# Half of the routed second layer as 16-bit products in a modulated mixture-of-experts block

### Which function is being tuned?

```python
def _L0_ffn_ref(x, rW, rb, W1, b1, W2, b2, sW1, sb1, sW2, sb2):
    ...
    gates = xf @ rW + rb
    topk_vals, topk_idx = jax.lax.top_k(gates, TOP_K)
    topk_probs = jax.nn.softmax(topk_vals, axis=-1)
    ...
    h = _gelu(jnp.einsum('td,edh->eth', xf, W1) + b1[:, None, :])
    y = jnp.einsum('eth,ehd->etd', h, W2) + b2[:, None, :]
    moe = jnp.einsum('te,etd->td', w, y)
    return (shared + moe).reshape(B, L, D)
...
x = x + gb * _L0_ffn_ref(h, ...)
```

### What was edited?

The last two of the four 128-row parts of the routed second layer become three 16-bit products each, like the first layer. For that ScalarE writes, ahead of the loop, a copy of the second layer's weights times 64 into the memory of the first layer's raw weights: half of it in 32 bits, half as a 16-bit high part, after VectorE has made that expert's first-layer low halves. VectorE adds the 16-bit low part. In the loop VectorE splits half of each tile's activations, 256 of 512 columns, into a 16-bit high and low part. The routing weights are divided by 64 (and multiplied back where the shares of the biases are made).

```diff
+SPLIT = 2
+WHOLE = (HC - SPLIT) * P
...
+        w2s = w1_raw[:]
+        w2s16 = w1_raw[:].bitcast(F16)
+        w2_now16 = gd[:].bitcast(F16).rearrange("p s k t -> p s (k t)")
+        hs16 = sb("hs16", [P, UNROLL, 2, SPLIT * P], F16)
...
+            def second_high(e):
+                act.wait_ge(wlo_done, e + 1)
+                s.activation(w2s[:, NS + e, 0:WHOLE], w2_raw[:, NS + e, 0:WHOLE], ACT.Copy, scale=WSCALE)
+                s.activation(w2s16[:, NS + e, 2 * WHOLE:2 * WHOLE + SPLIT * P], w2_raw[:, NS + e, WHOLE:H], ACT.Copy,
+                             scale=WSCALE).then_inc(w2hi_done, 1)
...
                 if u - FRONT_UNITS < NE:
                     weights_high(u - FRONT_UNITS)
+                if u - (BEFORE - NE) >= 0:
+                    second_high(u - (BEFORE - NE))
...
-                step(ts(wgt[:, 0, i4], wgt[:, 1, i4], 1.0, None, ALU.add))
+                step(ts(wgt[:, 0, i4], wgt[:, 1, i4], 1.0, WSCALE, ALU.add, ALU.mult))
...
+            def second_low(e):
+                dve.wait_ge(w2hi_done, e + 1)
+                hi = slice(2 * WHOLE, 2 * WHOLE + SPLIT * P)
+                stt(w2s16[:, NS + e, hi.stop:2 * H], w2_raw[:, NS + e, WHOLE:H], WSCALE, w2s16[:, NS + e, hi],
+                    ALU.mult, ALU.subtract).then_inc(w2lo_done, 1)
...
-                step(tt(share[:].rearrange("p i (k e) -> p i k e", k=TOPK), pick[:, i4, :, :],
-                        rows[:].bitcast(F32)[:, i4, :, WEIGHT:WEIGHT + 1].to_broadcast([P, QT, TOPK, NE]), ALU.mult))
+                step(stt(share[:].rearrange("p i (k e) -> p i k e", k=TOPK), pick[:, i4, :, :], WSCALE,
+                         rows[:].bitcast(F32)[:, i4, :, WEIGHT:WEIGHT + 1].to_broadcast([P, QT, TOPK, NE]), ALU.mult, ALU.mult))
...
+            for e in range(NE):
+                second_low(e)
             dve.wait_ge(tiles_done, 2)
             dve.wait_ge(wlo_done, NE)
+            dve.wait_ge(w2lo_done, NE)
...
-                v.tensor_copy(w2_now[:, n % 2, :], w2_raw[:, bass.ds(e + NS, 1), :]).then_inc(r_second, 1)
+                v.tensor_copy(w2_now[:, n % 2, :], w2s[:, bass.ds(e + NS, 1), :]).then_inc(r_second, 1)
+
+            def split_high(t, k):
+                n = k % UNROLL
+                dve.wait_ge(r_act, t + (k + 1))
+                if from_tile(t, k, UNROLL):
+                    dve.wait_ge(r_down, t + (k + 1 - UNROLL))
+                v.tensor_copy(hs16[:, n, 0, :], hs[:, n, WHOLE:H]).then_inc(r_hshi, 1)
+
+            def split_low(t, k):
+                n = k % UNROLL
+                dve.wait_ge(r_hshi, t + (k + 1))
+                tt(hs16[:, n, 1, :], hs[:, n, WHOLE:H], hs16[:, n, 0, :], ALU.subtract).then_inc(r_hslo, 1)
...
                 if inside(t, k - 1):
+                    split_high(t, k - 1)
                     take_second(t, k - 1, experts[k])
+                    split_low(t, k - 1)
...
-                for ch in range(HC):
+                for ch in range(HC - SPLIT):
                     c128 = slice(ch * P, ch * P + P)
-                    last = mm(o, hs[:, n, c128], w2_now[:, n % 2, c128], start=ch == 0, stop=ch == HC - 1)
+                    mm(o, hs[:, n, c128], w2_now[:, n % 2, c128], start=ch == 0, stop=False)
+                pe.wait_ge(r_hslo, t + (k + 1))
+                for ch in range(SPLIT):
+                    c128 = slice(ch * P, ch * P + P)
+                    high, low = (w2_now16[:, n % 2, 2 * WHOLE + (half * SPLIT + ch) * P:2 * WHOLE + (half * SPLIT + ch + 1) * P]
+                                 for half in range(2))
+                    mm(o, hs16[:, n, 0, c128], high, start=False, stop=False)
+                    mm(o, hs16[:, n, 0, c128], low, start=False, stop=False)
+                    last = mm(o, hs16[:, n, 1, c128], high, start=False, stop=ch == SPLIT - 1)
                 last.then_inc(r_down, 1)
```

More of the change, by code:

```diff
@@ L198, in program @@
         whi_done, wlo_done, b2_done = sem("whi_done"), sem("wlo_done"), sem("b2_done")
+        w2hi_done, w2lo_done = sem("w2hi_done"), sem("w2lo_done")
+        r_hshi, r_hslo = sem("r_hshi"), sem("r_hslo")
         share_done, shareT_turned, shareT_done = sem("share_done"), sem("shareT_turned"), sem("shareT_done")
```

### Where does the old version spend its time?

The page is one execution under the profiler, slowest core; times in us unless marked ns, Lnnn a source line. Parts: engine busy times, 40 slices in busy tenths (PEclk is TensorE's granted clock), DMA queues, the critical chain, the costliest instruction groups (busy, mean ns, idle before and its releaser), DMA issues.

```text
span 197.0 us, 5077 instructions
## 1 busy us (share of the span) xinstructions
PE 164.0 (83%) x1356; PEld 122.6 (62%) x1356; DVE 140.4 (71%) x597; ACT 108.9 (55%) x296; POOL 124.6 (63%) x166
## 2 busy tenths in 40 slices
PE   0540844686859999999998999999999999989992
PEld 0220634564535455544433999999999999984691
DVE  2999999999999680889960876586677658520264
ACT  2192223444832645378644888888788888855100
POOL 3625467875555887787987577876777777772000
PEclk9999997579996999999999999999999999999998
DMA  6947996011001221111124422322222232000784
GB/s 182 338 176 220 340 397 221 20 46 39 2 27 57 67 82 41 57 41 54 53 84 122 98 71 80 84 73 76 79 74 62 60 76 67 29 21 4 234 268 138
DMA packets 22528, 20.99 MB, mean 107 GB/s; under 512 B 3112, under 2 KB 17756, under 8 KB 22514
## 3 DMA queue, kind: packets, MB, share of 16 engines
q1 hardware_dynamic: 17568, 14.76, 25.2%
q0 software_dynamic: 2272, 4.24, 6.5%
q10 hardware_dynamic: 2674, 1.83, 3.1%
HBM read 13.87 MB, written 6.35 MB: 103 GB/s over the span
## 4 chain that ended last, share of the span: by engine, by line
PE 63%; DVE 24%; issue 4%; POOL 4%; ACT 2%; DMA 1%; DVEq 0%; POOLq 0%
PE psY L1255 10%; PE psG L1255 9%; PE psY L1134 7%; PE psA L1134 5%; PE psU L1115 3%; DVE h L794 3%; PE psU L1117 3%; PE psU L1116 3%; PE psU L1241 2%; PE psU L1242 2%; PE psU L1243 2%; DVE xh L788 2%; DVE pq L766 2%; POOL expert_rows L428 2%; DVE stats L667 2%
## 5 line engine op out<-in xcount | busy, mean ns | idle before, releaser
L482 POOL DMA_INDIRECT expert_results<-pq,to_row x39 | 38.6, 991 | 17.7 <-issue 11.2
L428 POOL DMA_INDIRECT expert_rows<-rows,pos x32 | 37.4, 1170 | 10.5 <-issue 9.0
L544 ACT ACTIVATE hs<-psU,par 128x512 f32<-128x512 f32 x32 | 21.8, 687 | 19.9 <-PE psU L1117 19.9
L600 ACT ACTIVATE hs<-psU,b_now 128x128 f32<-128x128 f32 x80 | 22.7, 368 | 6.0 <-PE psU L1243 5.4
L1001 DVE COPY gs<-w1hl 128x1024 f16 x39 | 17.4, 447 | 11.6 <-issue 11.4
L1076 PE MATMUL psA<-CTga,gd 128*128 128x128 f32 x64 | 12.5, 355 | 12.5 <-POOL gd L393 10.7
L1255 PE MATMUL psY<-gd,hs 128*128 128x128 f32 x160 | 22.2, 281 | 0.0
L1134 PE MATMUL psY<-hs,w_raw 128*128 128x512 f32 x42 | 21.6, 603 | 0.0
L1255 PE MATMUL psG<-gd,hs 128*128 128x128 f32 x152 | 21.0, 281 | 0.0
L1010 DVE COPY gd<-w_raw 128x512 f32 x39 | 18.7, 481 | 2.0 <-PE psG L1255 1.0
L1076 PEld LDWEIGHTS psA<-CTga,gd 128*128 128x128 f32 x64 | 10.6, 250 | 14.7 <-POOL gd L393 13.7
(11 more groups left out here) (249 smaller groups left out, 451.1 us busy)
## 6 DMA issues: line engine op xcount, KB each, us to landing
w_raw<-in_w SPq DMA_DIRECT2D x20, 256.0 KB, 6.7
xg<-expert_rows SPq DMA_DIRECT2D x39, 65.0 KB, 1.9
mtab<-modulation SPq DMA_DIRECT2D x8, 256.0 KB, 5.0
w_raw<-expert_results SPq DMA_DIRECT2D x8, 256.0 KB, 5.2
x_sb<-in_x SPq DMA_DIRECT2D x4, 256.0 KB, 5.4
rows<-rows SPq DMA_DIRECT2D x8, 128.0 KB, 2.2
out<-w_raw ACTq DMA_DIRECT2D x8, 128.0 KB, 1.9
expert_results<-pq,to_row POOLq DMA_INDIRECT x39
```

The source lines that it names most:

```text
L428: g.indirect_dma_start(rows_dram, bass.IndirectOffsetOnAxis(ap=pos[:, n:n + 1], axis=0), rows[:, i, k, :], None).then_inc(s_sent[q >= EARL ...
L482: g.indirect_dma_start(back_dram, bass.IndirectOffsetOnAxis(ap=to_row[:, n:n + 1], axis=0), yg[:, n, :], None, bounds_check=T * TOPK - 1, ...
L544: s.activation(hs[:, u % 4, :], sharedU[u % 2][:], ACT.Gelu, bias=p_("b1")[:, r:r + 1], scale=1.0 / WSCALE).then_inc(act_done, 1)
L600: last = s.activation(hs[:, n, ch * P:ch * P + P], routedU[n][:, ch * P:ch * P + P], ACT.Gelu, bias=b1_now[:, n, ch:ch + 1], scale=1.0 / W ...
```

### What were the times without the change?

| what | value |
|---|---|
| time, median of 3 runs | 199.28 us (199.2 to 199.9) |
| the profiled execution | 198.85 us, span 197.0 us |
| TensorE matmul, busy | 164.0 us (83%) |
| VectorE, busy | 140.4 us (71%) |
| GpSimd, busy | 124.6 us (63%) |
| ScalarE, busy | 108.9 us (55%) |
| chain that ended last | TensorE 63%, VectorE 24% |

### Faster or slower?

The edit cost 2.9% of the run time.

| kernel | time, median | loop: first to last second-layer product |
|---|---|---|
| before | 199.59 us (4 runs) | 65.0 us |
| after | 205.43 us (4 runs) | 69.7 us |

The ratio is 1.0288, with a 95% interval of 1.0251 to 1.0325: 5.8 us slower. The last column is read from the two traces, from the start of the first product of the routed second layer to the end of the last: 110.70 to 175.73 us before, 111.79 to 181.47 us after. So 4.7 us of it lie in the routed loop.

What follows compares the result with a forecast made beforehand. The prediction took VectorE to become the routed loop's bound in place of TensorE: 199.3 us, plus 13 us in the loop and 1 us from the weight pass ahead of it, about 213 us, range 206 to 218.

Steps and rivals of the forecast that it cites:

- The main cause: In the routed loop, VectorE becomes the bound in place of TensorE, at some 2.08 us a tile, 0.35 us more.
- The price of the passes: On VectorE in the loop: subtraction about 0.33 us, 16-bit copy 0.2 to 0.3 us, together 0.55 us a tile.
- The room of VectorE: In the steady loop, only 6.1 us of waits for TensorE is usable, 0.2 us a tile; 8.9 us of issue stays.
- the loop's term: Routed loop: 0.35 us more a tile, or 13 us over 38 tiles.
- The strongest way to the other side: In the loop, VectorE's gaps and stretched copies shrink, its step stays under TensorE's 1.58 us: about 195 us; faster had 0.06.
- TensorE's saving: Routed second layer: two parts cost 0.33 us for 0.48; TensorE alone 1.58 us a tile, 5.5 us less, lost in waits.
- The weight pass ahead of the loop: Ahead of the loop, ScalarE's new pass waits for the first low half, delaying a GELU and TensorE: 1 us more.
- ScalarE's stall: Ahead of the loop, ScalarE waits for the first low half, ready near 95.1 us; a GELU slips by up to 2 us.
- the 1 us charged to the end: Ahead of the loop, TensorE, busy throughout, slips with the delayed GELU, making the kernel end 1 us later.

### Why was the prediction right in direction and wrong in size?

The prediction was 213 us (206 to 218), slower; measured were 205.4 us, slower, but 5.8 us instead of 13.4, and outside the range.

**The main cause, right.** The change makes VectorE the bound of the routed loop. Its two new passes over 128x256 a tile bring a turn of four tiles to 7.41 us, where TensorE's products had set 6.91 us. Put alone into the kernel before, with every product left in 32 bits, the two passes took 204.9 us against 199.1; taken out of the changed kernel they left 196.4 us (a ratio of 0.9757 to 0.9890 to the kernel before). So the passes cost all of the loss, and they also swallow the 2.7 us (4.1 us in the loop alone) that the 16-bit products are worth.

**The price of the passes, right.** The forecast was 0.2 to 0.3 us for the 16-bit copy and 0.33 us for the subtraction; in the trace the next operation starts 0.20 to 0.31 us after the copy's start, 0.24 in the mean, and 0.33 us after the subtraction's. The 0.29 us from which the upper end came is the recorded length of a copy of as many columns; those copies too lie only 0.21 us apart from start to start. For the same 256 columns the new copy is faster than the subtraction, though it writes the same type. The Trainium skill, page "VectorE: DVE Perf Modes", section "The perf-mode tier table (the rule you actually need)", rates a 32-bit copy within SBUF at 2× and a two-input operation on 32-bit data at 1×; the trace agrees with that, 0.20 us for the unstretched copy against 0.33 us.

**The room of VectorE, the step that failed.** The prediction took VectorE's 8.9 us of idle time at the turns of its loop, labelled "issue" in the 54 us of steady loop, as a fixed cost, and counted as room only the 6.1 us in which it waited for TensorE, 0.2 us a tile. With a single pass of 0.33 us a tile added to the kernel before, more than that room, the time was 199.5 against 199.1 us (a ratio of 0.9981 to 1.0047): nothing, where the prediction's way of counting gives some 5 us. The issue time had shrunk to 5.1 us and the waits for TensorE from 6.1 to 1.9 us. The next turn began 1.47 us after the start of the last weight copy, against 1.57 us without the pass between them: the register work for the next turn runs while the last pass is still under way. In the changed kernel the gap is 0.71 us a turn for 1.13. That the gap is register work is shown by the changed kernel with the experts' numbers fixed and not loaded: it has no gap at the turn.

The sum redone per turn: the prediction in effect had the old operations at 4.79 us (37.41 us busy in 54, 6.91 us a turn), 2.2 us of passes and 1.34 us of fixed idle time (all but the waits for TensorE), 8.3 us. The trace has 6.72 us of work and 0.69 us of gap, 7.41 us. Of the 0.92 us of difference, 0.65 us is idle time that did not stay: 0.45 us at the turn, and 0.2 us in small pieces elsewhere, which are gone. The other 0.27 us is that the work is less than the old operations and the new passes added up. The old copies got shorter: from the start of the second layer's weight copy to the next start it was 0.45 us in the mean before and is 0.39 us now, and for the first layer's 0.37 and 0.35 us (copies with no idle time behind them, 118 to 172 us). Over nine and a half turns the 0.92 us is 8.7 us, about what the loop's term was off: 13 us forecast, 4.7 us measured.

**The strongest way to the other side, half right.** It said that issue gaps and stretched copies would shrink when VectorE is pressed. They did, but not down to TensorE's pace: 1.68 us a step and 0.18 us of gap a tile are still above the 1.62 us at which TensorE runs the new products by itself. With the register loads of the turn left out, and fixed addresses in their place, the changed kernel took 196.1 us, 3 us less than the kernel before, and TensorE's step was 1.62 us again: what the loads and the addressing cost VectorE decides whether it or TensorE sets the pace of the loop.

**TensorE's saving, a little too large.** Six 16-bit products for two 32-bit ones were to save 0.14 us a tile; with VectorE's passes out of the way the tile went from 1.73 to 1.62 us, 0.11 us: the two 32-bit products that are left take 0.50 us beside the 16-bit ones, where half of the four took 0.475. This did not change the outcome, since TensorE waits.

**The weight pass ahead of the loop, too dear.** ScalarE's stall came as forecast: it waited 1.58 us for the first low half, and one GELU slipped by 1.9 us, beside the 0.5 us by which this execution was late already at 90 us. But the GELUs behind it caught up to within 0.2 us of that. From the start of the last GELU ahead of the stall to the first product of the routed second layer it is 18.4 us in the kernel before, 18.7 us with the passes alone, 18.8 us with the weight pass and the new products alone, and 19.0 us with the whole change, so some 0.3 to 0.4 us is left of the 1 us charged to the end. The passes alone lost 2.66% and the whole change 2.88%; what the weight pass adds to the total lies inside the intervals. Some 0.8 us more lies behind the loop, in the profiled execution of the changed kernel alone. In that trace the data of the last store had landed by 202.0 us, and a packet of the instruction queue moved at 202.3 to 202.7 us, so late in none of the other traces; that the end waited for it is not shown.

### What carries over to other kernels?

An engine's idle time that a profile labels "issue" need not be a fixed cost: count it once from the last operation that the register work follows, and see what fits beneath it, before calling the engine full. The room left on the second-busiest engine is all that a change may spend to shorten the busiest one, and here one pass on the tile was free, while two cost more than the products saved. A label on a wait names what ended last by the record, so take the labelled work away to see if the wait stays.

### What did the runs show of the hardware?

- VectorE's register work at the turn of a loop runs beside its own operations: the gap was 1.13 us behind a weight copy and 0.66 us with a pass of 0.41 us behind that copy. The Trainium skill, page "Perfetto Trace Analysis", section "DVE / Act Engine Instruction (TENSOR_ADD, Activation, etc)", says that the sequencer is free to fetch on once an instruction is pushed into the wait queue. The traces agree in that the pass and the register work overlap; what is left of the gap, 0.66 us, shows that the overlap is not full. With fixed numbers in place of the loads the gap was gone.
- Two 32-bit products took 0.50 us beside 16-bit ones (142.93 to 143.43 us) where four in a row took 0.95 us, so a mixed stream gave back a little of the saving.
- VectorE's copies of one shape do not all take the same time: the second layer's weight copy took 0.41 or 0.57 us in the same turn of the changed kernel. What stretches them stays open.
